# First attention of a four-layer hybrid: scores two steps behind the projection, and a normalisation through ScalarE's logarithm and exponential one step later

## The chip, the cores and the metric

The kernel runs on one core of a Trainium2 chip. The metric is the device time of one execution in microseconds. Before the change three runs gave 2172.93 us as their median (2167.07 to 2173.95).

## The reference

Four layers run one after the other on 4 sequences of 1024 tokens of 256 values: a linear attention with 16 heads of 16, a mixture of 16 experts (two per token), a landmark attention, and the experts again. Each layer takes the layer norm of x and adds its result to x. The change is in the first one:

```
q, k, v = (x @ W.T + b for Wq, Wk, Wv)      # 16 heads of 16
q, k = elu(q) + 1, elu(k) + 1               # the feature map
numerator   = q . cumsum(k v^T)             # along the 1024 tokens
denominator = max(q . cumsum(k), 1e-6)
out = (numerator / denominator) @ Wo.T + bo
```

The first router (16 logits of the layer norm of the new x, the best two experts of each token, their places in the experts' slots) is computed in the same stage.

## The kernel before

`linear_attention` works through 32 tiles of 128 tokens in a software pipeline. In step `it` each engine runs its part of several tiles; a part with lag L works on tile `it - L`. The order within a step is written out by hand, once for each engine, in the functions `step`. The engines meet through semaphores alone, and each engine runs its instructions in the order written, so a wait holds up all that stands behind it. The lags are LX 0 (first layer norm), LA 1 (projection), LB 2 (scores and heads), LC 3 (output projection and residual), LD 4 and LE 5 (router), so there are 37 steps. VectorE's and ScalarE's steps 8 to 31 are a loop of eight steps, the others and all of TensorE's are written out.

What a tile passes through, with the lines of the kernel before:

- VectorE's layer norm (L477 to L483, L545) makes a_xln; GpSimd takes the root (L269). TensorE transposes it (L378), ScalarE copies it out of PSUM into a_turned (L311).
- TensorE's projection makes q and k in sixteen recorded matmuls (L414) and the values v (L461). ScalarE makes exponential and relu of q and k (L319, L321), VectorE puts them together into a_phi, the feature map (L563). GpSimd makes a_qm, the queries masked by the parity of their head (L277). VectorE adds the bias to v and spreads it into a_vz (L583).
- TensorE's scores are two halves of four matmuls (L343), called S0 and S1 here. VectorE multiplies each half by the causal mask into a_sc (L489): mask0 and mask1. The part of the earlier tokens, "carried", comes from a_state (L353), the part of the same tile from a_sc with a_vz and ones (L363), both into one PSUM bank that holds numerators (columns 0 to 255) and denominators (256 to 511). L437 sums the state, VectorE copies it (L592, L593).
- The normalisation on VectorE, three instructions in a row: the denominator's maximum (L569, a_den), the reciprocal (L571, a_rec), the product with the numerators (L575, a_oT).
- TensorE's output projection, called Y here (L393), VectorE's residual add (L512 bias, L515), the second layer norm (L478, L554, a_xr), transposed (L448), copied by ScalarE (L328), the logits (L402, L520).
- Every eight tiles the routing of the group: 32 numbered operations on VectorE (`Routing.vector`), put one at a time into twelve places of a step, over four steps; counts on TensorE (`Routing.count`, L745, L747). GpSimd scatters two sets of rows per tile into the experts' slots (L759), some 15 steps later.

PSUM is full: four banks are shared by the scores (columns 0 to 255) and, in the other columns, by Y, v, the logits and the counts. So the writers of a bank wait until the readers of its other half are done. That is why TensorE waits before Y until a_vz of the step before is written (`v_ready`), and before S1 until mask0, the residual add and the logits have been read:

```
at_least(pe, s_ready, 2 * min(max(it - LB, 0), NT) ...)
at_least(pe, v_ready, min(it - LA, NT) ...)
```

Of the kernel before, what the change touches and what calls it, by code (L numbers as in the profile page):

```python
# [15 lines left out]
P = 128  # L16
# [97 lines left out]
def linear_attention(nc, core, x_in, wqkT, wvT, woT, bqk, bv, bo, rwT, rb):  # L114
# [6 lines left out]
    LX, LA, LB, LC, LD, LE = 0, 1, 2, 3, 4, 5  # L121
# [3 lines left out]
    with ExitStack() as stack:  # L125
# [18 lines left out]
        phi = B.sb("a_phi", [P, 2, 4, P])  # L144
        qm = B.sb("a_qm", [P, 2, 2, 2, P])

        vz = B.sb("a_vz", [P, 2, 2 * PR, 80])
# [5 lines left out]
        rec = B.sb("a_rec", [P, 256])  # L153
        oT = B.sb("a_oT", [P, 2, KD, P])
# [31 lines left out]
        o_chain = B.sem("a_o_chain")  # L186
        o_ready = B.sem("a_o_ready")
# [17 lines left out]
        with nc.Block() as block:  # L205
# [37 lines left out]
            def _(pool):  # L243
# [14 lines left out]
                def step(it, u, turn, live):  # L258
                    par = u % 2
                    if live(LC):  # L260
# [4 lines left out]
                    if live(LX):  # L265
                        i = it

                        at_least(pool, ln_chain, 3 * i + 3)
                        pool.tensor_tensor(rstd[:, par:par + 1], mv[:, par, 1:2], core.minus_half[:, :], ALU.pow).then_inc(ln_rstd, 1)  # L269
                    if live(LA):  # L270
                        i, q = it - LA, (par + LA) % 2
# [4 lines left out]
                        for half in range(2):  # L276
                            ins = pool.tensor_tensor(qm[:, q, half, :, :], phi[:, q, half:half + 1, :].to_broadcast([P, 2, P]),  # L277
                                                     cst[:, C_PARITY:C_PARITY + 2].unsqueeze(2).to_broadcast([P, 2, P]), ALU.mult)
# [21 lines left out]
            def _(act):  # L300
                act.wait_ge(loaded, 16 * N_LOADS)

                def step(it, u, turn, live):
                    par = u % 2
                    if live(LA) or live(LB):
# [6 lines left out]
                                       ACT.Copy).then_inc(turned_ready, 1)  # L312
                    if live(LA):
# [22 lines left out]
            def _(pe):  # L336
# [3 lines left out]
                def scores(i, q, half):  # L340
                    for r in range(PR):
                        rows32 = slice(32 * r, 32 * r + 32)
                        pe.matmul(b_s[r][:, 0:256], phi[rows32, q, 2 + half, :], qm[rows32, q, half, :, :],  # L343
                                  start=True, stop=True).then_inc(s_psum, 1)

                def carried(u, q):

                    for half in range(2):
                        for kind in range(2):
                            at = 256 * kind + P * half  # L350
                            for r in range(PR):
                                rows32 = slice(32 * r, 32 * r + 32)
                                pe.matmul(b_o[rows32, at:at + P], state[rows32, half, kind, :], phi[rows32, q, half, :],  # L353
                                          start=(half == 0 and kind == 0), stop=False, skip_group_check=True)

                def heads(u, q, half):
                    fresh = (u - LB) % 8 == 0 and half == 0
                    for odd in range(2):
                        for kind in range(2):
                            at = 256 * kind + P * half  # L360
                            for r in range(PR):
                                mine = vz[:, q, PR * half + r, 32 * odd:32 * odd + 32] if kind == 0 else ones[:, odd, :]
# [5 lines left out]
                def step(it, u, turn, live):  # L368
                    par = u % 2
                    if live(LA) or live(LB):  # L370
# [8 lines left out]
                        if live(LB):  # L379
                            i, q = it - LB, (par + LB) % 2  # L380
                            at_least(pe, phi_ready, i + 1)
                            for k in range(KD):
                                ins = pe.transpose(b_t[:, 256 + P * k:256 + P * k + P], phi[:, q, 2 + k, :], ident)
                        ins.then_inc(turned_psum, 1)

                    at_least(pe, s_ready, 2 * min(max(it - LB, 0), NT) if isinstance(it, int) else 2 * (it - LB))
                    at_least(pe, v_ready, min(it - LA, NT) if isinstance(it, int) else it - LA)
                    if live(LC):
                        i, q = it - LC, (par + LC) % 2
                        at_least(pe, o_ready, i + 1)  # L390
                        at_least(pe, x_chain, 4 * (i - 1) + 1)
                        for k in range(KD):
                            ins = pe.matmul(b_y, oT[:, q, k, :], wo[:, k, :], start=(k == 0), stop=(k == KD - 1))  # L393
                        ins.then_inc(y_psum, 1)
                    if live(LE):
                        i = it - LE
                        at_least(pe, xrT_ready, i + 1)
                        at_least(pe, logits_read, i)
                        if u == DONE + 2 and live(LE + GT + 1):
                            routing.count(pe, turn - 1, b_counts)  # L400
                        for k in range(KD):
                            ins = pe.matmul(b_logits, xrT[:, k, :], rw[:, k, :], start=(k == 0), stop=(k == KD - 1))  # L402
                        ins.then_inc(logits_psum, 1)
                    if live(LB):
                        i, q = it - LB, (par + LB) % 2
                        at_least(pe, qm_ready, i + 1)
                        scores(i, q, 0)
                    if live(LA):
# [7 lines left out]
                        ins.then_inc(qk_psum, 1)  # L416
                    if live(LB):
# [8 lines left out]
                        if live(LC):  # L426
                            at_least(pe, x_chain, 4 * (it - LC) + 1)
                        if live(LE):
                            at_least(pe, logits_read, it - LE + 1)
                        if u == DONE + 2 and live(LE + GT + 1):  # L430
                            routing.wait_counts_taken(pe, turn - 1)
                        scores(i, q, 1)
                        heads(u, q, 0)
                        at_least(pe, turned_ready, it - LA + 1)
                        for half in range(2):
                            for r in range(PR):
                                ins = pe.matmul(b_st[32 * r:32 * r + 32, 80 * half:80 * half + 80],  # L437
                                                turned[:, par, 1, half, 32 * r:32 * r + 32], vz[:, q, PR * half + r, :],
# [15 lines left out]
                    if live(LA):  # L454
                        i, q = it - LA, (par + LA) % 2
                        if not live(LB):
                            if live(LC):
                                at_least(pe, x_chain, 4 * (it - LC) + 1)
                        at_least(pe, v_ready, i)
# [1402 lines left out]
```

## Time and profile before

| what | us |
|---|---|
| median of three runs | 2172.93 (2167.07 to 2173.95) |
| the profiled execution's own time | 2169.91 |
| its span | 2168.1 |
| TensorE busy in it | 1891.7 (87%) |
| VectorE busy in it | 1184.6 (55%) |
| ScalarE busy in it | 775.1 (36%) |
| mean granted clock of TensorE | 0.923 |

The first attention takes about a fifth of the span. Busy shares over the whole span say little about it; it is read from the timeline of single steps: for each engine, the start and the length of each instruction, and in brackets the idle time ahead of it with the instruction that ended it. Instructions of VectorE overlap a little: one that waits for nothing starts before the one ahead of it has ended, so costs are taken from start to start.

### The profile page before, as it was taken

The numbers are of one execution on the slowest core, as the hardware profiler recorded it, in microseconds if no ns is written. First come the engines' busy times: TensorE is split into PE (matmuls) and PEld (weight loads), VectorE is DVE, ScalarE is ACT, GpSimd is POOL, SyncE is SP. The second block draws the span as 40 slices with busy tenths as digits, with TensorE's granted clock in tenths as the row PEclk, the third lists the DMA queues.
The fourth block names the chain that finished last, engine by engine and source line by source line (L and its number), as shares of the span: only waits on it lengthen the run. The fifth ranks groups of instructions, "written<-read, shape, count | busy, mean of one in ns | idle before, by whom it ended". The sixth has DMA issues, their size and how long they took to land. (4 is left out here: it accounts for less than half of the span.)

```text
span 2168.1 us, 48173 instructions
## 1 busy us (share of the span) xinstructions
PE 1891.7 (87%) x19420; PEld 1678.7 (77%) x19420; DVE 1184.6 (55%) x2980; ACT 775.1 (36%) x1337; POOL 844.4 (39%) x670
## 2 busy tenths in 40 slices
PE   5888888729999999958999988988982899999998
PEld 4666666529999999955865865865762899999998
DVE  4777877724455444425466566566462544455443
ACT  2222222115555445523322332332230544555443
POOL 2212333355555665531101321321303465555564
PEclk9999999959999999978996997997985899999999
DMA  9500001133445544351000000000101544444542
GB/s 366 214 12 22 31 34 34 47 138 87 118 126 131 131 123 104 89 114 53 3 1 20 27 16 20 27 16 20 42 11 49 147 125 105 120 115 128 131 119 25
DMA packets 108583, 175.70 MB, mean 81 GB/s; under 512 B 13824, under 2 KB 89088, under 8 KB 106368
## 3 DMA queue, kind: packets, MB, share of 16 engines
q1 hardware_dynamic: 79232, 135.32, 18.7%
q0 software_dynamic: 29184, 38.03, 9.3%
q8 instruction: 119, 1.95, 0.4%
q14 instruction: 48, 0.39, 0.1%
HBM read 104.31 MB, written 69.01 MB: 80 GB/s over the span
## 5 line engine op out<-in xcount | busy, mean ns | idle before, releaser
L990 ACT ACTIVATE f_e_h<-psum,expert_b 128x640 f32<-128x640 f32 x128 | 101.9, 796 | 225.8 <-PE psum L945 225.8
L990 ACT ACTIVATE g_e_h<-psum,expert_b 128x640 f32<-128x640 f32 x128 | 101.9, 796 | 224.7 <-PE psum L945 224.7
L960 PE MATMUL psum<-g_e_w_high,g_e_hT_low 128*128 128x256 f32 x640 | 179.2, 280 | 0.0
L960 PE MATMUL psum<-f_e_w_high,f_e_hT_low 128*128 128x256 f32 x640 | 179.2, 280 | 0.0
L958 PE MATMUL psum<-f_e_w_high,f_e_hT_high 128*128 128x256 f32 x640 | 179.2, 280 | 0.0
L959 PE MATMUL psum<-f_e_w_low,f_e_hT_high 128*128 128x256 f32 x640 | 179.2, 280 | 0.0
L958 PE MATMUL psum<-g_e_w_high,g_e_hT_high 128*128 128x256 f32 x640 | 179.2, 280 | 0.0
L959 PE MATMUL psum<-g_e_w_low,g_e_hT_high 128*128 128x256 f32 x640 | 179.2, 280 | 0.0
L943 PE MATMUL psum<-f_e_tokT_high,f_e_w_high 128*128 128x320 f32 x512 | 163.4, 319 | 1.5 <-DVE f_e_tokT_low L1021 1.5
L943 PE MATMUL psum<-g_e_tokT_high,g_e_w_high 128*128 128x320 f32 x512 | 162.9, 318 | 1.5 <-issue 1.5
L944 PE MATMUL psum<-f_e_tokT_low,f_e_w_high 128*128 128x320 f32 x512 | 159.4, 311 | 0.0
L945 PE MATMUL psum<-f_e_tokT_high,f_e_w_low 128*128 128x320 f32 x512 | 159.2, 311 | 0.0
L944 PE MATMUL psum<-g_e_tokT_low,g_e_w_high 128*128 128x320 f32 x512 | 158.9, 310 | 0.0
L945 PE MATMUL psum<-g_e_tokT_high,g_e_w_low 128*128 128x320 f32 x512 | 158.8, 310 | 0.0
L1051 DVE TENSOR_TENSOR f_e_hT_low<-f_e_h,f_e_hT_high 128x640 fp32r<-128x640 f32 x128 | 103.9, 822 | 89.9 <-ACT f_e_hT_high L994 87.8
L1051 DVE TENSOR_TENSOR g_e_hT_low<-g_e_h,g_e_hT_high 128x640 fp32r<-128x640 f32 x128 | 103.9, 822 | 89.2 <-ACT g_e_hT_high L994 87.1
L887 POOL TENSOR_TENSOR f_e_w_low<-expert_w,f_e_w_high 128x2048 fp32r<-128x2048 f32 x16 | 73.7, 4609 | 182.8 <-ACT f_e_w_high L1000 182.8
L887 POOL TENSOR_TENSOR g_e_w_low<-expert_w,g_e_w_high 128x2048 fp32r<-128x2048 f32 x16 | 73.8, 4610 | 182.3 <-ACT g_e_w_high L1000 182.3
L902 POOL DMA_INDIRECT x_middle<-f_e_y,f_e_row_at x80 | 124.3, 1553 | 35.3 <-issue 20.8
L902 POOL DMA_INDIRECT out<-g_e_y,g_e_row_at x80 | 123.8, 1547 | 35.4 <-issue 20.8
L489 DVE TENSOR_TENSOR a_sc<-psum,const 128x1024 f32<-128x1024 f32 x64 | 78.3, 1224 | 82.3 <-PE psum L343 82.0
L958 PEld LDWEIGHTS psum<-g_e_w_high,g_e_hT_high 128*128 128x128 f32 x640 | 120.4, 188 | 0.0
(283 smaller groups left out, 5190.7 us busy)
## 6 DMA issues: line engine op xcount, KB each, us to landing
expert_w<-in_w SPq DMA_DIRECT2D x64, 1024.0 KB, 8.1
slots_dram<-a_zero SPq DMA_DIRECT2D x2, 10400.0 KB, 47.0
f_e_tok<-slots_dram SPq DMA_DIRECT2D x16, 650.0 KB, 9.4
g_e_tok<-slots_dram SPq DMA_DIRECT2D x16, 650.0 KB, 9.3
x_tokens_a<-in_x SPq DMA_DIRECT2D x4, 1024.0 KB, 10.2
x_middle<-x_tokens_a SPq DMA_DIRECT2D x8, 512.0 KB, 3.3
out<-x_tokens_b SPq DMA_DIRECT2D x8, 512.0 KB, 2.9
x_tokens_b<-x_middle SPq DMA_DIRECT2D x3, 1024.0 KB, 10.9
```

What stands on the lines that cost most here:

```text
L489: dve.tensor_tensor(sc[:, half, :, :, :], s_all.rearrange("p r (h t) -> p r h t", h=2), cst[:, C_CAUSAL:C_CAUSAL + P].unsqueeze(1).unsquee ...
L887: pool.tensor_tensor(w1_low[:, :, :], w1b[:, :, :], w1_high[:, :, :].bitcast(F32), ALU.subtract).then_inc(w1_split, 1)
L902: pool.indirect_dma_start(out=target[:, :], out_offset=bass.IndirectOffsetOnAxis(ap=row_at[:, v, t:t + 1], axis=0), in_=y[:, v, t, :], in_ ...
L943: pe.matmul(out, high, tokT_high[:, v, k, s], start=(k == 0), stop=False)
L944: pe.matmul(out, high, tokT_low[:, v, k, s], start=False, stop=False)
L945: ins = pe.matmul(out, low, tokT_high[:, v, k, s], start=False, stop=(k == KD - 1))
L958: pe.matmul(out, high, w2_high[:, v, c, :], start=(c == 0), stop=False)
L959: pe.matmul(out, high, w2_low[:, v, c, :], start=False, stop=False)
L960: ins = pe.matmul(out, low, w2_high[:, v, c, :], start=False, stop=(c == KF - 1))
L990: act.activation(h[:, c % RING, :].rearrange("p (a b) -> p a b", a=2), psum[:, 2 * (c % 2):2 * (c % 2) + 2, 0:HALF], ACT.Gelu, bias=b1b[:, ...
L1051: dve.tensor_tensor(hT_low[:, c, :], h[:, c % RING, :], hT_high[:, c, :].bitcast(F32), ALU.subtract).then_inc(h_split, 1)
```

## The change

1. The lags become LX 0, LA 1, LM 1, LB 3, LC 4, LD 5, LE 6. Scores and heads of a tile now run two steps after its projection, so a_phi and a_vz get rings of four tiles instead of two, and there are 38 steps.
2. The masked queries (LM) are made in the step of their feature map, as they were, but now a whole step and more before the scores read them. GpSimd's two roots change places.
3. The normalisation of a tile moves from the end of the step of its heads to the next step, and the reciprocal is replaced: VectorE writes the denominator, ScalarE takes the logarithm of it and then the exponential of minus that (a_rec, a first guess of 1/d), VectorE refines it in two instructions, r' = -(d r - 2) r, kept with its sign turned, and multiplies the numerators by minus that. ScalarE's table is loaded once by hand at the start.
4. TensorE's step is reordered: transposes, S0, projection, values, carried part, then Y and the logits, then S1 and the rest. Y now waits for a_vz of its own step.
5. VectorE's step is reordered to match, and the last part of the routing, 18 operations that were spread over two steps, is put into one.

The diff, cut to its core, first the lags and ScalarE:

```diff
-    LX, LA, LB, LC, LD, LE = 0, 1, 2, 3, 4, 5
+    LX, LA, LM, LB, LC, LD, LE = 0, 1, 1, 3, 4, 5, 6
...
+                act.add_instruction(mybir.InstLoadActFuncSet(..., act_func_set_id=6))
...
+                    if live(LC):
+                        i = it - LC
+                        act.wait_ge(o_chain, 3 * i + 1)
+                        act.activation(ln[:, :], den[:, :], ACT.Ln).then_inc(ln_ready, 1)
+                        act.wait_ge(ln_ready, i + 1)
+                        at_least(act, o_ready, i)
+                        act.activation(rec[:, :], ln[:, :], ACT.Exp, scale=-1.0).then_inc(seed_ready, 1)
```

On TensorE, Y and the logits leave their place ahead of S0:

```diff
-                    at_least(pe, v_ready, min(it - LA, NT) if isinstance(it, int) else it - LA)
-                    if live(LC):
-                        at_least(pe, o_ready, i + 1)
-                        at_least(pe, x_chain, 4 * (i - 1) + 1)
-                        for k in range(KD):
-                            ins = pe.matmul(b_y, oT[:, q, k, :], wo[:, k, :], ...)
```

On TensorE, the values go behind the projection, Y and the logits behind the carried part:

```diff
+                        if live(LB):
+                            at_least(pe, s_ready, 2 * (it - LB) + 1)
+                        at_least(pe, v_ready, i)
+                        for k in range(KD):
+                            ins = pe.matmul(b_v, turned[:, par, 0, k, :], wv[:, k, :], ...)
                     if live(LB):
                         at_least(pe, o_ready, i)
                         at_least(pe, st_ready, i)
                         if (u - LB) % 8 != 0:
-                            carried(u, q)
+                            carried((u - LB) % 4)
                         at_least(pe, s_ready, 2 * i + 1)
+                        at_least(pe, v_ready, min(it - LA + 1, NT))
+                    if live(LC):
+                        at_least(pe, o_ready, i + 1)
+                        for k in range(KD):
+                            ins = pe.matmul(b_y, oT[:, q, k, :], wo[:, k, :], ...)
```

On VectorE, the normalisation:

```diff
-                        dve.tensor_scalar(den[:, :], b_o[:, 256:512], DEN_EPS, None, ALU.max).then_inc(o_chain, 1)
-                        dve.reciprocal(rec[:, :], den[:, :]).then_inc(o_chain, 1)
-                        dve.tensor_tensor(oT[:, q, :, :]..., b_o[:, 0:256], rec[:, :], ALU.mult).then_inc(o_ready, 1)
...
+                    if live(LC):
+                        dve.wait_ge(o_psum, i + 1)
+                        dve.tensor_scalar(den[:, :], b_o[:, 256:512], DEN_EPS, None, ALU.max).then_inc(o_chain, 1)
+                    if live(LB):
+                        mask(it - LB, 0)
+                    if live(LC):
+                        dve.wait_ge(seed_ready, i + 1)
+                        dve.tensor_tensor(off[:, :], den[:, :], rec[:, :], ALU.mult).then_inc(o_chain, 1)
+                        dve.wait_ge(o_chain, 3 * i + 2)
+                        dve.scalar_tensor_tensor(off[:, :], off[:, :], -2.0, rec[:, :], ALU.add, ALU.mult).then_inc(o_chain, 1)
+                        dve.wait_ge(o_chain, 3 * i + 3)
+                        dve.scalar_tensor_tensor(oT[:, q, :, :]..., b_o[:, 0:256], -1.0, off[:, :],
+                                                 ALU.mult, ALU.mult).then_inc(o_ready, 1)
```

On VectorE, the routing's last part:

```diff
-                        routing.vector(dve, turn - 1, routing.PLACE[k - 4])
-                    if u == DONE + 3 and k < 10 and live(LE + GT + 2):
-                        routing.vector(dve, turn - 1, routing.PLACE[8 + k])
+                        for n in routing.PLACE[18 * (k - 4) // 8:18 * (k - 3) // 8]:
+                            routing.vector(dve, turn - 1, n)
```

How the instructions stand, first on TensorE, from the values or transposes of one step to S1 (L393, L402, L343, L414, L353 of the kernel before are Y, logits, scores, projection and carried part). Before:

```order
L461 MATMUL psum<-a_wv,a_turned 128x256 x2
L378 MATMUL psum<-const,a_xln 128x128 x2
L383 MATMUL psum<-const,a_phi 128x128 x2
L393 MATMUL psum<-a_wo,a_oT 128x256 x2
L402 MATMUL psum<-a_rw,a_xrT 128x16 x2
L343 MATMUL psum<-a_qm,a_phi 128x256 x4
L414 MATMUL psum<-a_turned,a_wqk 128x128 x8
L353 MATMUL psum<-a_phi,a_state 32x128 x16
L343 MATMUL psum<-a_qm,a_phi 128x256 x4
```

And in the changed kernel, whose line numbers are its own:

```order
L393 MATMUL psum<-const,a_xln 128x128 x2
L398 MATMUL psum<-const,a_phi 128x128 x2
L358 MATMUL psum<-a_qm,a_phi 128x256 x4
L417 MATMUL psum<-a_turned,a_wqk 128x128 x8
L424 MATMUL psum<-a_wv,a_turned 128x256 x2
L368 MATMUL psum<-a_phi,a_state 32x128 x16
L440 MATMUL psum<-a_wo,a_oT 128x256 x2
L448 MATMUL psum<-a_rw,a_xrT 128x16 x2
L358 MATMUL psum<-a_qm,a_phi 128x256 x4
```

Between Y and S1 there were the logits, S0, the projection and the carried part; now there are the logits alone.

The second place is VectorE, from mask1 to the last instruction ahead of the next mask0 or behind it. Before:

```order
L489 TENSOR_TENSOR a_sc<-psum,const 128x1024
L545 TENSOR_SCALAR a_xln<-x_tokens_a,a_mv,a_rstd 128x256
L554 TENSOR_SCALAR a_xr<-x_tokens_a,a_mv,a_rstd 128x256
L563 SCALAR_TENSOR_TENSOR a_phi<-a_er 128x512
L569 TENSOR_SCALAR a_den<-psum 128x256
L571 RECIPROCAL a_rec<-a_den 128x256
L575 TENSOR_TENSOR a_oT<-psum,a_rec 128x256
L583 TENSOR_TENSOR a_vz<-psum,a_bias_v 128x8x2x16
L592 TENSOR_TENSOR a_state<-psum,const 128x2x32
L593 TENSOR_TENSOR a_state<-psum,const 128x2x32
```

And in the changed kernel, from the feature map to the product (mask1, the residual add, the logits and a layer norm stand ahead of it, the other layer norm, the bias and a_vz behind it):

```order
L593 SCALAR_TENSOR_TENSOR a_phi<-a_er 128x512
L603 TENSOR_SCALAR a_xr<-x_tokens_a,a_mv,a_rstd 128x256
L612 TENSOR_TENSOR a_state<-psum,const 128x2x32
L613 TENSOR_TENSOR a_state<-psum,const 128x2x32
L521 TENSOR_SCALAR a_den<-psum 128x256
L500 TENSOR_TENSOR a_sc<-psum,const 128x1024
L529 TENSOR_TENSOR a_off<-a_den,a_rec 128x256
L531 SCALAR_TENSOR_TENSOR a_off<-a_off,a_rec 128x256
L535 SCALAR_TENSOR_TENSOR a_oT<-psum,a_off 128x256
```

The reciprocal is gone, mask0 stands between the denominator and the first instruction that needs ScalarE's a_rec, and a_vz has moved behind the first layer norm.

## Rows read from the trace of the kernel before

**Rows 1.** The page: its head, and the granted clock in 40 slices.
```profile
span 2168.1 us, 48173 instructions
...
PEclk9999999959999999978996997997985899999999
```

**Rows 2.** One tile, a_oT: duration min/median/max in ns, first and last start.
```profile
L575 DVE TENSOR_TENSOR a_oT<-psum,a_rec x32: 423/424/425, 36.4 to 424.1; 128x256 f32<-128x256 f32 x32
```

**Rows 3.** Windows, one step: us, then busy us (instructions) of TensorE, its loads, VectorE, ...
```profile
core 0: us, PE busy (x) PEld busy (x) DVE busy (x) ACT busy (x) POOL busy (x), PEclk, DMA share, GB/s
235.00:246.60 11.60, 9.90 (x163) 7.98 (x163) 9.18 (x26) 3.15 (x10) 4.60 (x7) 1.00 0.07 24
```

**Rows 4.** Timeline of VectorE, one step: start us, us, instruction, idle time ahead.
```profile
237.27 1.23 DVE L489 TENSOR_TENSOR a_sc<-psum,const 128x1024 f32<-128x1024 f32 x1 [2.08 <-PE psum L343]
238.41 0.41 DVE L512 TENSOR_TENSOR x_tokens_a<-x_tokens_a,a_bias_o 128x256 f32 x1
238.93 0.42 DVE L515 TENSOR_TENSOR x_tokens_a<-x_tokens_a,psum 128x256 f32 x1
...
239.39 0.42 DVE L478 BATCH_NORM_STATS2 a_stats<-x_tokens_a 128x6 f32 x1
...
240.07 0.15 DVE L483 TENSOR_SCALAR a_mv<-a_mv 128x1 f32<-128x1 f32 x1
...
241.04 1.22 DVE L489 TENSOR_TENSOR a_sc<-psum,const 128x1024 f32<-128x1024 f32 x1
...
242.83 0.68 DVE L563 SCALAR_TENSOR_TENSOR a_phi<-a_er 128x512 f32<-128x512 f32 x1
243.49 0.42 DVE L569 TENSOR_SCALAR a_den<-psum 128x256 f32<-128x256 f32 x1
243.95 1.75 DVE L571 RECIPROCAL a_rec<-a_den 128x256 f32<-128x256 f32 x1
245.74 0.42 DVE L575 TENSOR_TENSOR a_oT<-psum,a_rec 128x256 f32<-128x256 f32 x1
246.08 0.41 DVE L583 TENSOR_TENSOR a_vz<-psum,a_bias_v 128x256 f32<-128x256 f32 x1
246.41 0.21 DVE L592 TENSOR_TENSOR a_state<-psum,const 128x64 f32<-128x64 f32 x1
```

**Rows 5.** Timeline of TensorE, the same step and the start of the next.
```profile
235.03 1.10 PE L393 MATMUL psum<-a_wo,a_oT 128*128 128x256 f32 x4 [1.67 <-DVE a_vz L583]
235.97 0.51 PE L402 MATMUL psum<-a_rw,a_xrT 128*128 128x16 f32 x4
236.41 0.71 PE L343 MATMUL psum<-a_qm,a_phi 32*128 32x256 f32 x8
237.06 2.05 PE L414 MATMUL psum<-a_turned,a_wqk 128*128 128x128 f32 x16
...
240.04 0.71 PE L343 MATMUL psum<-a_qm,a_phi 32*128 32x256 f32 x8
...
246.60 1.10 PE L393 MATMUL psum<-a_wo,a_oT 128*128 128x256 f32 x4 [1.67 <-DVE a_vz L583]
```

**Rows 6.** Timeline of TensorE: first and last of eight slow projections, one slow Y.
```profile
85.08 3.49 PE L414 MATMUL psum<-a_turned,a_wqk 128*128 128x128 f32 x16
...
156.90 2.04 PE L393 MATMUL psum<-a_wo,a_oT 128*128 128x256 f32 x4 [2.62 <-DVE a_vz L583]
...
365.57 3.20 PE L414 MATMUL psum<-a_turned,a_wqk 128*128 128x128 f32 x16
```

**Rows 7.** Timeline of ScalarE, the same step.
```profile
242.45 0.38 ACT L328 ACTIVATE a_xrT<-psum 128x256 f32<-128x256 f32 x1 [1.14 <-PE psum L448]
```

**Rows 8.** Timeline of VectorE: two operations of the routing, the second dependent.
```profile
431.66 0.29 DVE L672 SCALAR_TENSOR_TENSOR a_r_key<-a_r_eq,const 128x128 f32<-128x128 f32 x1
431.99 0.29 DVE L674 TENSOR_REDUCE a_r_which<-a_r_key 128x8 f32<-128x128 f32 x1
```

**Rows 9.** Timeline of ScalarE at the start: table load and first copy.
```profile
16.84 1.28 ACT L311 ACT_TABLE_LOAD   x1 [16.84 <-PE psum L378]
18.14 0.38 ACT L311 ACTIVATE a_turned<-psum 128x256 f32<-128x256 f32 x1
```

More of the change, by code:

```diff
@@ L143, in linear_attention @@
         er = B.sb("a_er", [P, 2, 2, 4, P])
-        phi = B.sb("a_phi", [P, 2, 4, P])
+        phi = B.sb("a_phi", [P, 4, 4, P])
         qm = B.sb("a_qm", [P, 2, 2, 2, P])
-        vz = B.sb("a_vz", [P, 2, 2 * PR, 80])
+        vz = B.sb("a_vz", [P, 4, 2 * PR, 80])
         ones = B.sb("a_ones", [P, 2, 32])
@@ L301, in _ @@
                 act.wait_ge(loaded, 16 * N_LOADS)
+                act.add_instruction(mybir.InstLoadActFuncSet(name=nc.get_next_instruction_name(), engine=mybir.EngineType.Activation, act_func_set_id=6))
                 def step(it, u, turn, live):
@@ L338, in _, with scores, carried @@
                 pe.wait_ge(made, N_MADE)
-                def scores(i, q, half):
+                def scores(q, ring, half):
                     for r in range(PR):
                         rows32 = slice(32 * r, 32 * r + 32)
-                        pe.matmul(b_s[r][:, 0:256], phi[rows32, q, 2 + half, :], qm[rows32, q, half, :, :],
+                        pe.matmul(b_s[r][:, 0:256], phi[rows32, ring, 2 + half, :], qm[rows32, q, half, :, :],
                                   start=True, stop=True).then_inc(s_psum, 1)
-                def carried(u, q):
+                def carried(ring):
                     for half in range(2):
@@ L352, in carried @@
                                 rows32 = slice(32 * r, 32 * r + 32)
-                                pe.matmul(b_o[rows32, at:at + P], state[rows32, half, kind, :], phi[rows32, q, half, :],
+                                pe.matmul(b_o[rows32, at:at + P], state[rows32, half, kind, :], phi[rows32, ring, half, :],
                                           start=(half == 0 and kind == 0), stop=False, skip_group_check=True)
@@ L382, in step @@
                             for k in range(KD):
-                                ins = pe.transpose(b_t[:, 256 + P * k:256 + P * k + P], phi[:, q, 2 + k, :], ident)
+                                ins = pe.transpose(b_t[:, 256 + P * k:256 + P * k + P], phi[:, (u - LB) % 4, 2 + k, :], ident)
                         ins.then_inc(turned_psum, 1)
-                    at_least(pe, s_ready, 2 * min(max(it - LB, 0), NT) if isinstance(it, int) else 2 * (it - LB))
-                    at_least(pe, v_ready, min(it - LA, NT) if isinstance(it, int) else it - LA)
-                    if live(LC):
-                        i, q = it - LC, (par + LC) % 2
-                        at_least(pe, o_ready, i + 1)
-                        at_least(pe, x_chain, 4 * (i - 1) + 1)
-                        for k in range(KD):
[L393 to L403, printed above, removed]
+                    at_least(pe, s_ready, 2 * min(it - LB, NT))
+                    at_least(pe, x_chain, 4 * min(it - 1 - LC, NT - 1) + 1)
+                    at_least(pe, logits_read, it - LE)
+                    if u == (DONE + 3) % GT and live(LE + GT + 2):
+                        routing.wait_counts_taken(pe, turn - 1 - (DONE + 3) // GT)
                     if live(LB):
@@ L453, in step @@
                         heads(u, q, 1).then_inc(o_psum, 1)
[L454 to L459, printed above, removed]
-                        for k in range(KD):
-                            ins = pe.matmul(b_v, turned[:, par, 0, k, :], wv[:, k, :], start=(k == 0), stop=(k == KD - 1))
-                        ins.then_inc(v_psum, 1)
                 pipeline(pe, NT, LE, GT, step, loop=False)
```

134 lines of the change are left out of this document (73 added, 61 removed).

## The prediction

> **What bounds the kernel now.** I read the page first: the span is 2168.1 us, and the row of the granted clock dips several times in the first eight of its 40 slices, where the first attention runs [rows 1]. The change touches this stage alone. Its length shows in the instruction that writes a_oT, once per tile: 32 of them, from 36.4 to 424.1 us [rows 2], so 31 intervals of 12.5 us on average, 387.7 in all. What comes ahead of it (loads, the first tiles) and behind it (routing of the last group, scatters, experts) moves with it as a block.
>
> Next one undisturbed step, at the full clock: the sums of each engine [rows 3], then the timeline of VectorE [rows 4] and TensorE [rows 5]. The step from 235.03 to 246.60 takes 11.57 us, and TensorE is idle in it once, for 1.67 us, until a_vz is written; the other 9.90 it works without a gap. I follow what ends last. Call Y the output projection, S0 and S1 the two halves of the scores, mask0 and mask1 their two masks. From Y at 235.03 TensorE runs Y, logits, S0, the projection, the carried part and S1 in one piece, 5.01 us, to 240.04. mask1 begins 1.00 later (241.04) and VectorE is then busy without a gap for 5.45 us to the end of a_vz (246.08 + 0.41); Y follows 0.11 later. 5.01 + 1.00 + 5.45 + 0.11 = 11.57. So the step is a ring through both engines, and the reciprocal lies on it with 245.74 - 243.95 = 1.79.
>
> The rest of the 387.7 is 387.7 - 31 x 11.57 = 29 us. Part of it is the clock: in 8 of 30 steps the sixteen matmuls of the projection take some 3 us and more instead of 2.05 (3.49 at 85.08, the first, and 3.20 at 365.57, the last [rows 6]); that is, they run in part at the lower of the two levels, 1.2 instead of 2.4 GHz; about 1.4 us each on this line, some 12 us, more with its neighbours. The remaining 17 I give to the routing of three groups.
>
> **The step after the change.** In the new order the work between Y and S1 on TensorE is the logits alone; S0, projection, values and the carried part stand ahead of Y. On VectorE everything from mask1 to a_vz is one piece, with the durations of [rows 4] (start to start; an independent instruction of 256 columns costs 0.34, a dependent one 0.52, as 238.41 to 238.93). Counted from the start of mask1:
> mask1 1.14 (237.27 to 238.41); the residual add, logits, and the second layer norm's statistics 1.24 (238.93 to 240.17, 0.10 behind the start at 240.07), 2.38; phi 0.66, 3.04; xr 0.33, 3.37; two state writes 0.26, 3.63; the denominator 0.34, 3.97; mask0 1.14, 5.11; the three new instructions, two of them behind their forerunner, 0.52 + 0.52 and the third 0.34, 6.49; the first layer norm 0.78 (239.39 to 240.17), 7.27; the bias 0.33, 7.60; a_vz itself 0.41, 8.01. Then 0.11 to Y, 0.94 + 0.44 for Y and logits, and 0.86 from the start of S1 to its mask (as 236.41 to 237.27): **10.36 us, 1.21 less than 11.57**.
>
> TensorE's own ring: 9.90 of work, and about 0.3 between the transposes and the projection, which now waits with only S0 in between for ScalarE's copy; 10.2, so it is close behind, and its wait at Y shrinks from 1.67 to about 0.4. V waits for mask0, which ends at 5.2 on the count above, while the projection ends near 5.7; the carried part waits for a_oT (6.6) and ends at 7.7, before a_vz: both cost nothing, while VectorE is not later than this.
>
> **ScalarE's logarithm.** The round trip takes the reciprocal's place beside mask0, not on the ring. No row shows a logarithm; the nearest is the copy of 128x256 with 0.38 us [rows 7]. The denominator is written at 3.63 + 0.42 = 4.05; logarithm and exponential with 0.04 to 0.06 for each hand-over end at 4.95, and VectorE comes free from mask0 at 5.11. The cover is 0.16 us; if each activation took 0.1 us more, the cover would be gone, and every further 0.1 on the pair costs 3 us over 31 steps. ScalarE has the place: its eight activations for phi come only after the projection. From below the two could cost nothing, from above, with no cover at all, 0.9 a step, 28 us; I take nothing, since the copy is the same engine on the same shape.
>
> **Routing.** Each of the three groups inside the loop issues 32 numbered operations on VectorE. Before, some of them stood in its idle 2 us. Now the eighteen of the last part fall into one step, and all stand on the piece from mask1 to a_vz. A wide one costs 0.33 behind its forerunner (431.66 to 431.99 [rows 8]) and 0.20 between others (0.29 less the usual overlap), a small one half of that: 16 wide and the rest small give about 7.5 us, and the counting matmuls, which stand between Y and S1 as they did, 0.6. 8.1 x 3 = 24 us, against some 17 or less before.
>
> **The other queues.** GpSimd is busy 4.6 us in a step, scatters included [rows 3], in a step of 10.4: roots, masked queries and scatters have room, and the masked queries now have a step to spare. The first root now stands ahead of the second on it and needs only that the scatters of the step before are through. SP only waits for residual adds, four tiles at a time, and nobody in the stage waits for its writes. Both cost nothing; if GpSimd were late by more than 2 us, VectorE would wait for it ahead of mask1.
>
> **Pipeline depth.** 38 steps instead of 37. The extra one lies at the head and has transposes, projection, values and phi, but no scores; between nothing and a whole step of 10.4 I take 5. At the end, the logits of the tile two behind must now be there before the residual add, about 0.6. At the head, the table load of 1.28 us on the first copy's path [rows 9] moves to a place where ScalarE still waits for data: -1.3. The row shows the copy starting at 18.14, right where the load ends. The Trainium skill, "ScalarE: Activation LUTs", section "What ACT_TABLE_LOAD costs", adds a drain of about 1.38 us to each switch; by that the head would gain 2.7, the trace shows no such time here, and the sum goes by the row.
>
> **The clock.** TensorE's wait at Y is what goes ahead of the slow stretches now. It falls to 0.4 us in plain steps, but in the step after the bunched routing it is some 4 us. I take five slow stretches, all there or at the end, where the steps have no projection. What runs slowly is then Y, logits and S1, 2.0 us at full clock and on the ring: 2 us each, 11 with the end.
>
> **Sum.** 28 full intervals x 10.36 = 290; the three last without a first layer norm about 9.9 each, 30; routing 24; clock 11: 355 instead of 387.7, -33. Head and tail: 5 + 0.6 - 1.3 = +4. In all about -28. Waits that no row shows can only take from this, so I take -26: 2169.9 (the profiled execution's own time, span and what lies around it) - 26 = **2144 us**. That execution is 3 us under the median of the three runs, 2172.93; against this the forecast is 1.3% faster. A difference under 0.3%, 6.5 us, can't be told from none.
>
> **The rivals.**
> 1. The clock falls at Y in every step. For it: 8 of 30 steps show it with a wait of 1.67 (235.03 [rows 5]) to 2.62 (156.90 [rows 6]) ahead of Y, and the new order puts Y, logits and S1, all on the ring, right behind the wait. Against it: the wait is a quarter of what it was. 31 stretches instead of 5 cost 26 x 2.0 = 52: 2196 us, slower. It decides from 16 more slow stretches than I took (2176), so 21 of 31 steps. Chance 0.08. The Trainium skill, "TensorE: Matmul & The Clock Gate", section "A second HAM failure mode: psum-queue depth-cycling", says that short idle times between groups of matmuls let the clock go up and down; by that rule this rival holds as long as any wait is left. The trace agrees in that the full-clock steps here have a wait too, and do not fall each time.
> 2. The seed comes late: logarithm and exponential take 0.55 instead of 0.38, or wait for ScalarE. Then VectorE idles behind mask0 by 0.2 to 0.4, 6 to 12 us: 2150 to 2156, up to 2166. Chance 0.15.
> 3. No slow stretch is left, and the routing hides as it did: -11 - 8, 2125. Chance 0.12.
> 4. The ring is longer by waits that I don't see (0.8 to 1.1 a step), and nothing is left: 2168. Chance 0.07.
> 5. The change loads a table for each of the two functions, 2 x 1.28 a step. The seed would then be 2.4 late: 31 x 2.4 = 74, 2218. Against it: the list of ScalarE's instructions has one load, at the start of the stage. Chance 0.01. The Trainium skill, "ScalarE: Activation LUTs", section "Table sets: the hidden batching unit", names a set that holds both functions; by its price of a switch it would be 5.3 a step instead.
>
> **How the numbers follow.** The forecast, 2134 to 2154, has 0.57. Faster: forecast, 2 and 3, 0.84; the same: 4, 0.07; slower: 1 and 5, 0.09. The range reaches from rival 3, 2122, to the upper end of 2, 2166, and leaves out 1, 4 and 5 and a little at either end.
>
> **What would show it.** In the new profile: a_oT 32 times with a spacing near 10.4 in plain steps; mask0 followed by the first new instruction without idle time on VectorE (else rival 2, with the idle time put down to ScalarE's exponential); TensorE idle before Y for a_vz about 0.4, not 1.67; sixteen projection matmuls at 2.05 in nearly all steps, and Y, logits and S1 at 2.0 together (rival 1: about 4); steps with routing 2 to 5 us longer; the first a_oT near 40 instead of 36.4; one table load, ended before the first copy. The forecast is wrong if the plain step stays above 11, whatever the total.

## The result and the profile after

The changed kernel takes 2167.49 us (median of 20 runs, 2161.62 to 2171.04), the kernel before on the same chips 2172.73 (20 runs, 2164.61 to 2181.97): a ratio of 0.9976 [0.9965, 0.9987]. That is 0.24%, inside the 0.3% that the prediction called no difference, and 23.5 us above its 2144; the range ended at 2166. The profiled execution took 2169.47 us, 0.4 less than the one before. The traces below account for that 0.4; the medians are 5.2 apart, and executions of one kernel lie up to 17 us apart.

The page of the changed kernel, against [rows 1]:

```profile
span 2167.7 us, 48347 instructions
...
PEclk9999999759999999977997997997995899999999
```

The tile a_oT (columns as in [rows 2]):

```profile
L535 DVE SCALAR_TENSOR_TENSOR a_oT<-psum,a_off x32: 423/424/426, 38.9 to 421.0; 128x256 f32<-128x256 f32 x32
```

The stage's 31 intervals take 382.2 us instead of 387.7. The first product comes 2.5 later, and what lies behind the last one takes 2.7 more, so the span is the same to 0.4.

VectorE's timeline, one plain step from mask1 (L500) to the next:

```profile
97.90 1.22 DVE L500 TENSOR_TENSOR a_sc<-psum,const 128x1024 f32<-128x1024 f32 x1 [1.82 <-PE psum L358]
99.04 0.41 DVE L572 TENSOR_TENSOR x_tokens_a<-x_tokens_a,psum 128x256 f32 x1
...
100.17 0.15 DVE L494 TENSOR_SCALAR a_mv<-a_mv 128x1 f32<-128x1 f32 x1
100.28 0.69 DVE L593 SCALAR_TENSOR_TENSOR a_phi<-a_er 128x512 f32<-128x512 f32 x1
101.41 0.69 DVE L603 TENSOR_SCALAR a_xr<-x_tokens_a,a_mv,a_rstd 128x256 f32 x1 [0.44 <-POOL a_rstd L273]
102.03 0.21 DVE L612 TENSOR_TENSOR a_state<-psum,const 128x64 f32<-128x64 f32 x1
...
102.29 0.41 DVE L521 TENSOR_SCALAR a_den<-psum 128x256 f32<-128x256 f32 x1
102.62 1.21 DVE L500 TENSOR_TENSOR a_sc<-psum,const 128x1024 f32<-128x1024 f32 x1
103.75 0.41 DVE L529 TENSOR_TENSOR a_off<-a_den,a_rec 128x256 f32<-128x256 f32 x1
104.19 0.43 DVE L531 SCALAR_TENSOR_TENSOR a_off<-a_off,a_rec 128x256 f32<-128x256 f32 x1
104.66 0.42 DVE L535 SCALAR_TENSOR_TENSOR a_oT<-psum,a_off 128x256 f32<-128x256 f32 x1
...
106.15 0.42 DVE L553 TENSOR_TENSOR a_vz<-psum,a_bias_v 128x256 f32<-128x256 f32 x1
...
108.91 1.22 DVE L500 TENSOR_TENSOR a_sc<-psum,const 128x1024 f32<-128x1024 f32 x1 [1.82 <-PE psum L358]
```

The step takes 108.91 - 97.90 = 11.01 us, not 10.36. Up to a_phi the count holds: a_phi starts 2.38 after mask1, as predicted. a_xr starts at 3.51 instead of 3.04 and lasts 0.69 where 0.41 was usual; the state follows at 4.13 instead of 3.37. Of these 0.76 us only some 0.1 is made up again, as the three instructions behind mask0 follow each other at 0.44 and 0.47 instead of 0.52: a_vz ends 8.67 after mask1 where 8.01 was forecast. VectorE's only other idle time is the 1.82 ahead of mask1, which is the ring's way through Y and S1.

What a_xr waited for stands in GpSimd's timeline of the same step:

```profile
100.40 0.97 POOL L273 TENSOR_TENSOR a_rstd<-a_mv,minus_half 128x1 f32<-128x1 f32 x1 [4.77 <-DVE a_mv L494]
101.35 1.23 POOL L281 TENSOR_TENSOR a_qm<-a_phi,const 128x256 f32<-128x256 f32 x2
...
417.59 0.57 POOL L273 TENSOR_TENSOR a_rstd<-a_mv,minus_half 128x1 f32<-128x1 f32 x1 [6.45 <-DVE a_mv L494]
```

The second layer norm's root takes 0.97 us beside a_phi, but 0.57 at 417.59, in the drain (the last steps, when the pipeline empties), with nothing on VectorE beside it. a_xr runs beside the masked queries; at 418.19, without them, it takes 0.41. The whole stage shows the same: the root takes 0.93 to 0.99 in the 23 steps in which it starts beside a_phi and 0.56 to 0.59 in the other nine; a_xr takes 0.69 or 0.70 in the 26 steps in which it runs beside the masked queries and 0.41 in the other six. In the kernel before, GpSimd's root and VectorE's a_xr lie far apart and have no such neighbour:

```profile
240.31 0.57 POOL L264 TENSOR_TENSOR a_rstd<-a_mv,minus_half 128x1 f32<-128x1 f32 x1 [4.41 <-DVE a_mv L483]
```

```profile
242.50 0.41 DVE L554 TENSOR_SCALAR a_xr<-x_tokens_a,a_mv,a_rstd 128x256 f32 x1
```

There every root takes 0.55 to 0.59 and every a_xr 0.40 or 0.41.

ScalarE and TensorE in that step did what was forecast:

```profile
102.73 0.42 ACT L323 ACTIVATE a_ln<-a_den 128x256 f32<-128x256 f32 x1 [1.09 <-DVE a_den L521]
103.18 0.42 ACT L327 ACTIVATE a_rec<-a_ln 128x256 f32<-128x256 f32 x1
```

```profile
101.69 2.05 PE L417 MATMUL psum<-a_turned,a_wqk 128*128 128x128 f32 x16
103.88 1.13 PE L424 MATMUL psum<-a_wv,a_turned 128*128 128x256 f32 x4
105.13 1.08 PE L368 MATMUL psum<-a_phi,a_state 32*32 32x128 f32 x32
106.66 1.10 PE L440 MATMUL psum<-a_wo,a_oT 128*128 128x256 f32 x4 [0.45 <-issue]
```

Logarithm and exponential end at 103.60, 0.15 ahead of the instruction that needs them. The matmuls run at full clock, and Y waits 0.45. But V, the matmuls of the values, now starts 0.05 behind mask0's end (103.83) and the carried part 0.05 behind a_oT's: VectorE is late enough that these two wait as well.

Behind the step with the bunched routing TensorE idles long ahead of V and then runs V, the carried part and Y at the lower clock level, up to S1, which is at full clock again:

```profile
182.16 2.08 PE L424 MATMUL psum<-a_wv,a_turned 128*128 128x256 f32 x4 [7.90 <-DVE a_sc L500]
...
186.03 2.08 PE L440 MATMUL psum<-a_wo,a_oT 128*128 128x256 f32 x4
...
188.41 0.71 PE L358 MATMUL psum<-a_qm,a_phi 32*128 32x256 f32 x8
```

VectorE's waits over the stage (in us: total, number, longest) show a second loss:

```profile
DVE a_xr L603 <- POOL a_rstd L273: 11.6, 25, 0.7
DVE a_den L521 <- issue: 6.0, 2, 3.1
...
DVE a_off L529 <- ACT a_rec L327: 0.9, 1, 0.9
```

The wait on ScalarE's exponential occurs once, in the drain. The two at a_den wait for nothing recorded. In the timeline the first stands here:

```profile
177.43 0.19 DVE L746 TENSOR_TENSOR xn_tokens_a<-a_r_gate,a_r_total 128x16 f32 x1
180.56 0.42 DVE L521 TENSOR_SCALAR a_den<-psum 128x256 f32<-128x256 f32 x1 [2.94 <-issue]
...
189.27 1.23 DVE L500 TENSOR_TENSOR a_sc<-psum,const 128x1024 f32<-128x1024 f32 x1 [3.73 <-PE psum L358]
```

They lie between step 15 and 16 and between 23 and 24, where VectorE's loop of eight steps jumps back. The intervals of a_oT there are 19.55 and 19.70 us; the third bunch of routing, at the loop's exit without a jump, has 16.6.

### The profile page after: what moved, and what is told of

Read it like the earlier page. It is cut to its first block and busy times, and to the rows that moved or that the text cites. A ratio compares the mean times of both kernels' runs of the same rounds, so it can differ in the third digit from the quotient of the medians.

```text
span 2167.7 us, 48347 instructions
## 1 busy us (share of the span) xinstructions
PE 1895.0 (87%) x19420; PEld 1672.3 (77%) x19420; DVE 1167.9 (54%) x3012; ACT 800.5 (37%) x1402; POOL 860.6 (40%) x670
## 5 line engine op out<-in xcount | busy, mean ns | idle before, releaser
L980 PEld LDWEIGHTS psum<-g_e_w_high,g_e_hT_low 128*128 128x128 f32 x640 | 120.4, 188 | 0.0
## 6 DMA issues: line engine op xcount, KB each, us to landing
slots_dram<-a_zero SPq DMA_DIRECT2D x2, 10400.0 KB, 47.3
x_tokens_a<-in_x SPq DMA_DIRECT2D x4, 1024.0 KB, 10.2
```

The costliest lines, as they stand in the source:

```text
L980: ins = pe.matmul(out, low, w2_high[:, v, c, :], start=False, stop=(c == KF - 1))
```

## The experiments

Two theories came out of the trace. One: the plain step is long because a_xr waits on the ring for the slowed root and is slowed itself, 0.65 us a step. Two: the loop's jump costs VectorE some 3 us at each of two turns, in the open. Against them stood that the bunched routing, the logarithm or the clock took the gain. Each version ran 5 to 12 times and is compared with the kernel before on its own chip.

| run | us | ratio to before |
|---|---|---|
| e1_unrolled | 2158.65 | 0.9946 [0.9924, 0.9968] |
| e2_xr_late | 2143.59 | 0.9876 [0.9847, 0.9906] |
| e3_reciprocal | 2199.77 | 1.0129 [1.0102, 1.0156] |
| e4_unrolled_spread | 2156.42 | 0.9928 [0.9903, 0.9954] |
| e5_before_unrolled | 2171.35 | 1.0000 [0.9983, 1.0017] |
| e6_xr_late_unrolled | 2134.51 | 0.9838 [0.9813, 0.9863] |
| e7_slack_unrolled | 2138.92 | 0.9841 [0.9817, 0.9865] |
| e8_slack_spread | 2133.45 | 0.9825 [0.9798, 0.9851] |
| e9_slack_head | 2123.53 | 0.9777 [0.9754, 0.9800] |

**e1: the changed kernel, VectorE's steps written out.**

```diff
-                pipeline(dve, NT, LE, GT, step)
+                pipeline(dve, NT, LE, GT, step, loop=False)
```

> The changed kernel with VectorE's 38 steps of the first attention written out instead of looping over steps 8 to 31; nothing else differs. Theory A (going back to the loop's start costs VectorE about 2.9 us, and the change put the denominator, which TensorE's whole next step waits for, right behind it): the idle 2.94 us ahead of a_den at the two turn boundaries is gone, the intervals of 19.55 and 19.70 us fall to about the 16.6 of the third group, and the time falls by about 6 us, ratio to the kernel before 0.995 instead of 0.9976. Theory B (the idle time there is a wait for the bunched routing or for another engine): the 2.9 us stay in all or some of the intervals, and the time is that of the changed kernel.

VectorE's timeline at the same place:

```profile
178.15 0.18 DVE L746 TENSOR_TENSOR xn_tokens_a<-a_r_gate,a_r_total 128x16 f32<-128x16 f32 x1
178.24 0.42 DVE L521 TENSOR_SCALAR a_den<-psum 128x256 f32<-128x256 f32 x1
```

The idle time is gone, and the three bunched intervals are alike, 16.15, 16.16 and 16.15. The stage is 375.5 instead of 382.2, 6.7 less, and the ratio falls by 0.0030 against the changed kernel's, 6.5 us; the 95% intervals of the two ratios just overlap, so it is the trace that shows it. The jump was the second loss.

**e5: the kernel before, written out** with the same edit.

> The kernel before with VectorE's steps of the first attention written out, nothing else. Theory A (the way back to the loop's start costs VectorE 2.9 us there too, but in the kernel before it ran beside VectorE's wait of 2 us for the first scores, so nearly all of it was hidden): 0 to 2 us less than the kernel before, ratio 0.999 to 1.000. Rival (written-out code is faster or slower by itself, whatever the order): the same 6 to 9 us less as in the changed kernel, ratio about 0.996, or a loss.

No difference can be seen; the interval reaches 0.17%, 3.7 us. In the kernel before, a turn begins with mask0, which waits for S0, and most of the jump lay under that wait. Not all of it: at the two turns (200.45 and 303.19) mask0 began 1.63 and 1.35 behind the start of S0 instead of the usual 0.86, so some 1.3 us in all were in the open there too, too little for this run to tell. In the changed kernel the denominator opens the step and waits for nothing, and the jump is in the open whole.

**e2: a_xr behind a_xln.** The second layer norm's product is made one step later, away from a_phi and the masked queries, and GpSimd's copy of it with it (LD for LC).

```diff
                         dve.tensor_scalar(xln[:, par, :], x[:, it, :], mv[:, par, 0:1], ...)
+                    if live(LD):
+                        i, q = it - LD, (par + LD) % 2
+                        at_least(dve, r_rstd, i + 1)
...
+                        dve.tensor_scalar(xr[:, q, :], x[:, i, :], mv2[:, q, 0:1], ...)
...
-                    if live(LC):
-                        i, q = it - LC, (par + LC) % 2
-                        at_least(dve, r_rstd, i + 1)
...
-                        dve.tensor_scalar(xr[:, q, :], x[:, i, :], mv2[:, q, 0:1], ...)
```

> The changed kernel with a_xr moved on VectorE from between the feature map and the state writes to the next step, behind a_xln, where VectorE idles 1.8 us ahead of mask1 (GpSimd's copy of it follows one step later). Theory C (a plain step is 11.0 instead of the forecast 10.36 because a_xr waits 0.4 us for GpSimd's root, which runs 0.97 instead of 0.57 us beside the feature map, and then takes 0.69 instead of 0.41 beside the masked queries): plain steps fall by 1.0 to 1.1, to TensorE's own ring of about 10.2 to 10.3 at the lowest, so by 0.7 to 1.0 over some 28 steps: 20 to 28 us less than the changed kernel, ratio 0.985 to 0.989. Rival D (VectorE's order is not what ends last, TensorE already bounds the step): no difference. Rival E (only the instruction itself counts, the contention with GpSimd moves along to the state writes and the denominator): 0.33 a step, about 9 us.

Its timelines, GpSimd and then VectorE:

```profile
96.20 0.97 POOL L273 TENSOR_TENSOR a_rstd<-a_mv,minus_half 128x1 f32<-128x1 f32 x1 [4.78 <-DVE a_mv L494]
```

```profile
96.08 0.69 DVE L601 SCALAR_TENSOR_TENSOR a_phi<-a_er 128x512 f32<-128x512 f32 x1
96.69 0.22 DVE L612 TENSOR_TENSOR a_state<-psum,const 128x64 f32<-128x64 f32 x1
...
97.59 1.22 DVE L500 TENSOR_TENSOR a_sc<-psum,const 128x1024 f32<-128x1024 f32 x1 [0.23 <-PE psum L358]
...
101.99 0.41 DVE L568 TENSOR_SCALAR a_xr<-x_tokens_a,a_mv,a_rstd 128x256 f32 x1
```

The root still takes 0.97 beside a_phi, but nobody waits for it; the state follows a_phi at once, and a_xr takes 0.41. The plain step is 10.2 (from mask1 at 93.69 to 103.89), and by the ratios the kernel is 22 us faster than the changed one. That is the loss and, with it, a_xr's own time, which has left the ring too. TensorE is next: mask0 waits 0.23 for S0.

**e3: the changed order with the old reciprocal.** ScalarE's two instructions, the table load by hand and the refinement are left out.

```diff
-                act.add_instruction(mybir.InstLoadActFuncSet(..., act_func_set_id=6))
...
-                        dve.wait_ge(seed_ready, i + 1)
-                        dve.tensor_tensor(off[:, :], den[:, :], rec[:, :], ALU.mult)...
...
-                        dve.scalar_tensor_tensor(off[:, :], off[:, :], -2.0, rec[:, :], ...)
...
+                        dve.reciprocal(rec[:, :], den[:, :])...
...
-                        dve.scalar_tensor_tensor(oT..., b_o[:, 0:256], -1.0, off[:, :], ...)
+                        dve.tensor_tensor(oT..., b_o[:, 0:256], rec[:, :], ALU.mult)...
```

> The changed kernel with the old normalisation in the new place: ScalarE's logarithm and exponential and the two refining instructions are gone, VectorE takes the reciprocal behind mask0 and multiplies as before. This tells what the logarithm brings by itself. Theory F (what lies on VectorE's piece counts in full, ScalarE's round trip is covered by mask0): 1.79 + 0.34 instead of 0.44 + 0.47 + 0.34 plus what mask0 leaves, so about +0.9 a step, 26 us more than the changed kernel, ratio about 1.010. Rival G (the reciprocal would be hidden in the new order, for TensorE bounds the step): within 5 us of the changed kernel.

VectorE's timeline, behind mask0:

```profile
108.20 0.70 DVE L589 TENSOR_SCALAR a_xr<-x_tokens_a,a_mv,a_rstd 128x256 f32 x1 [0.44 <-POOL a_rstd L273]
...
110.55 1.74 DVE L518 RECIPROCAL a_rec<-a_den 128x256 f32<-128x256 f32 x1
112.32 0.42 DVE L522 TENSOR_TENSOR a_oT<-psum,a_rec 128x256 f32<-128x256 f32 x1
```

From a_rec to a_oT 1.77 instead of 0.91 (103.75 to 104.66): the step is 11.88, 0.87 longer, and by the ratios the kernel is 33 us slower than the changed one. Of these, 29 lie in the stage (411.4 instead of 382.2) and 2.6 ahead of its first product, where the table load stands in the first copy's way again. The logarithm does what it was forecast to do; the new order with the old reciprocal is 1.3% slower than the kernel before, since the losses of a_xr and of the jump are in it too.

**e4: e1, and the routing's last part over two steps again.**

```diff
-                        for n in routing.PLACE[18 * (k - 4) // 8:18 * (k - 3) // 8]:
-                            routing.vector(dve, turn - 1, n)
+                        routing.vector(dve, turn - 1, routing.PLACE[k - 4])
+                    if u == (DONE + 3) % GT and k < 10 and live(LE + GT + 2):
+                        routing.vector(dve, turn - 1 - (DONE + 3) // GT, routing.PLACE[8 + k])
```

> As the written-out variant, and the last eighteen operations of the routing are spread over two steps again, eight and ten, as in the kernel before. Theory H (every operation of the routing lies on VectorE's piece wherever it stands, so bunching costs nothing by itself, except that TensorE's long wait lets its clock fall and the next step begins at the lower level): the step with the last part loses about 2.5 us and the next gains as much; in all 0 to 4 us less than the written-out variant, from clock alone. Rival I (bunching is what costs: 18 operations in one step expose time that two steps would hide): 3 x 3 us or more less than the written-out variant.

The first group's two intervals are 14.04 and 12.94 instead of 16.15 and 13.42, but others grew (13.57 instead of 11.27 for the sixteenth, where Y at 214.61 runs at the lower clock and takes 1.65): the stage takes 374.1 instead of 375.5, and the ratios can't be told apart. The bunching did not eat the gain.

**e6: e1 and e2 together.**

> The changed kernel with both earlier edits: a_xr behind a_xln, and VectorE's steps written out. If the two costs are separate places on the same ring they add up: 2143.6 less 6 to 9, about 2136, ratio about 0.984. If TensorE bounds the step by now, the turn boundary is partly hidden: 2140 or more.

By the ratios 8 us less than e2 and 23 less than e1: the two losses add up.

**e7: e6, and the bias and the first layer norm's statistics behind a_vz as well,** with a_xr ahead of a_xln, so that the piece from mask1 to a_vz is shorter than TensorE's own work.

> As the last, and the first layer norm's statistics and the bias of the residual also move behind a_vz, into VectorE's idle time ahead of mask1. Theory (VectorE's piece from mask1 to a_vz and TensorE's own ring were within 0.2 us of each other in plain steps, and in routing steps VectorE's piece alone decides): plain steps fall little, from 10.2 to 10.0 or 10.1, but each group's routing hides up to 1.1 us in each of its three steps: 2136 less 10 to 14, about 2124, ratio about 0.978. Rival (a_xln comes too late, GpSimd's root for it waits behind GpSimd's other work, and mask1 waits for a_xln): plain steps of 10.5 or more, time 2140 or more.

A miss: no gain over e6. Most plain steps are 9.9 to 10.1 instead of 10.14, and the stage is 7 us shorter than e6's (342.5 instead of 349.7), but the head, what lies ahead of the first a_oT, is 9 us longer: 47.3 instead of 38.3. VectorE's timeline in the fill (the first steps, until every part has a tile), second a_vz:

```profile
29.78 0.42 DVE L545 TENSOR_TENSOR a_vz<-psum,a_bias_v 128x256 f32<-128x256 f32 x1 [4.73 <-PE psum L424]
```

With no other tile to work on, a_vz waits for a projection, and the layer norm of the next tile, which the next projection needs, stands behind it.

**e8: e7 with e4's routing.**

> As the last, with the last part of the routing spread over two steps. Theory (now a step has about 1 us on VectorE that hides work, so two steps hide twice as much as one): 3 x 1 us less than the last, 2120 to 2124. Rival (all on the ring wherever it stands): the same within 2 us.

The bunched interval is 13.55 to 13.69 instead of 15.65 and the stage 3.5 us shorter than e7's (339.0), but the ratios can't be told apart. The 2120 to 2124 expected were missed, as they rested on e7's forecast: the head is still late, 47.9.

**e9: e8, with the first four tiles' statistics ahead of a_vz.**

```diff
+                    if live(LX) and it < LC:
+                        variance(x[:, it, :], stats[:, par, :], mv[:, par, :], ln_chain, 3 * it)
...
                         dve.tensor_tensor(vz[:, (u - LA) % 4, ...], b_v..., bias_v..., ALU.add)
-                    if live(LX):
+                    if live(LX) and it >= LC:
                         variance(x[:, it, :], stats[:, par, :], mv[:, par, :], ln_chain, 3 * it)
```

> The changed kernel with VectorE's steps written out, the routing's last part over two steps, and the second layer norm's product, the bias and the first layer norm's statistics behind a_vz, but for tiles 0 to 3 the first layer norm's statistics stand ahead of a_vz, as in the changed kernel. Theory: what the last version but one and the last lost is the head alone (first a_oT at 47.3 and 47.9 us instead of 38.3), because during the fill a_vz waits for a projection that itself waits for the layer norm behind it. Then the first a_oT comes back to 38 to 39 us, the plain steps stay at 9.9 to 10.1, and the time is about 9 us under 2133: 2124 (2119 to 2130), 0.978 of the kernel before. Rival: the fill gains, but the step in which the order changes over, and the steps behind it, give most of it back (tile 4's statistics come late once more): first a_oT near 38 but the last one not under 385, time 2130 to 2134.

Its tile a_oT:

```profile
L536 DVE SCALAR_TENSOR_TENSOR a_oT<-psum,a_off x32: 424/424/426, 38.6 to 375.3; 128x256 f32<-128x256 f32 x32
```

The head is back at 38.6, and the stage takes 336.7 us instead of 387.7. The time is 2123.53 us, 2.2% less than the kernel before and less than every other version here. TensorE sets its plain steps:

```profile
97.40 1.03 PE L424 MATMUL psum<-a_wv,a_turned 128*128 128x256 f32 x4
98.36 1.08 PE L368 MATMUL psum<-a_phi,a_state 32*32 32x128 f32 x32
99.37 1.13 PE L440 MATMUL psum<-a_wo,a_oT 128*128 128x256 f32 x4
```

Y waits for nothing in this step, and VectorE waits for V (0.38 ahead of a_vz at 98.47).

## Why the prediction was wrong

The direction was right, the size was not: a gain of 5 us on the medians instead of 29. The sum had 355 us for the 31 intervals of the stage; 382.2 came.

- **The plain step, 10.36: wrong, in the term "xr 0.33".** From the start of a_phi to the state were 0.66 + 0.33 = 0.99 us in the sum, and 102.03 - 100.28 = 1.75 came: 0.76 more, 0.65 of it left in the step. a_xr both waits 0.44 and is slowed in 23 steps, 15 us; in five others it does one of the two, some 2 us more; beside the bunched routing it does neither (0.41 at 175.05). That is about 17 us. By the prediction's own test (a plain step above 11) its forecast fell. Rival 4, waits that no row showed, came nearest with its 2168; it named no place, and took 0.8 to 1.1 a step.
- **"The other queues ... Both cost nothing": wrong for GpSimd, and the cause of the first.** The argument counted GpSimd's busy time and its room, and took for granted that the root ends before its product is due. In the kernel before, the statistics ended at 240.22 (240.07 + 0.15 [rows 4]) and a_xr started at 242.50, with mask1 in between, and the root had ended at 240.88. In the changed order only a_phi stands between, 0.66; with a root of 0.57 a_xr would have waited about 0.1. The rest is that each was slowed: the root by 0.40 beside a_phi, a_xr by 0.28 beside the masked queries. No row of before could show that, as its roots and its a_xr had no such neighbour. The Trainium skill could have told it: "SBUF — State Buffer", section "Who interferes with whom", says that VectorE and GpSimd share a pair of ports: a VectorE instruction with both inputs in SBUF competes with a GpSimd instruction that reads SBUF, and one in a two-port mode, which a tensor_scalar can enter, competes as well and holds the pair to its end. The traces agree that a_phi and a_xr, which read SBUF alone, are the ones concerned: 0.97 against 0.57 for the root, 0.69 against 0.41 for a_xr. That the ports are the cause was not tried by itself, and no run shows whether a_xr runs in that mode.
- **A cost that was not in the sum: the jump of VectorE's loop,** 6.0 us at two turns. It was there before, for the most part under a wait (e5), and the change took the cover away. The front of the step was moved without asking what its old front had hidden. The Trainium skill, "Runtime: NRT & Kernel Launch", section "Instruction fetch mechanics", says that a taken branch to instructions that are not at hand stalls the engine until they are fetched; the trace shows 2.9 to 3.1 us, and none when the steps are written out (e1).
- **Routing 24 and clock 11: near in the sum, 39 against 35.** That is 382.2 less the 320 of the plain steps as forecast, the 17 of a_xr and the 6 of the jumps. A bunched step without the jump was 5 us longer than a plain one (16.15 in e1), the step behind it some 2. The slow stretches were five, as forecast, three behind a bunched step and two at the end; so rival 3 did not occur. But behind the first bunched step the idle time stands ahead of V, 7.90 us, and not ahead of Y, some 4; and what runs slowly is V, the carried part and Y, some 2.8 us more, and not Y, logits and S1.
- **The logarithm beside mask0: right.** It and the exponential take 0.42 each where 0.38 was taken, with 0.15 of cover left of 0.16, and e3 shows the worth of the replacement, 0.87 a step. Rivals 2 and 5 did not occur. Neither did rival 1: 26 Ys, behind waits of up to 1.87, take 1.10 at full clock, and the plain projections stay at 2.05. So here such a wait alone did not let the clock fall; on this the trace speaks against rival 1, where the prediction writes that it agrees.
- **Head and tail: +4.3 forecast, +5.2 measured.** The first a_oT came 2.5 later instead of 3.7 (ScalarE's first copy came at 16.67 instead of 18.14, 1.47 earlier: near the 1.3 taken from the row; the 2.7 that the prediction names beside it did not come). The end took 2.7 more instead of 0.6. About 1.6 of it is there when the experts' first matmul starts (477.2 instead of 478.6); the rest arises later, in stages that the change does not touch, and its cause stays open.

Together, 17 + 6 are 23 of the 27 us by which the stage was longer than the sum; the other 4 are in the routing and the clock. e6 undoes both losses at once: its stage is 349.7, 32.5 less than the changed kernel's. a_xr's own 0.33 left the ring as well, 31 x 0.33 = 10 of these; the other 22 agree with the 23.

## What to carry to other kernels

When a reordering puts two dependent instructions closer together, count the round trip through the other engine between them, even if that engine is idle most of the time, and ask which instruction of the first engine will run beside it. When a step gets a new first instruction, look for what the old one's wait was covering; a loop's jump may be part of it. An order that is best in the steady state can cost more in the fill than it brings (e7), and a few steps with the old order there can give it back (e9).

## What had not been expected of the hardware

A root of 128x1 on GpSimd takes 0.57 us alone, 0.72 beside VectorE's bias add (105.91 in the changed kernel) and 0.97 beside a_phi. The layer norm's product of 128x256 on VectorE takes 0.41 alone and 0.69 beside GpSimd's masked queries. The jump of a loop of eight steps leaves VectorE idle for 2.9 to 3.1 us with nothing recorded as its cause.
